# L1's last block attended in two halves of its heads, L0's first queries stacked by products, and the large loads issued behind L0's keys

## The chip, the cores and the metric

The kernel runs on the 8 cores of one Trainium2 chip. Each core computes the same program on its own share: the batch has 4 sequences, and two cores share one of them. The metric is the device time of the slowest core in microseconds; the program ends when the last core has stored its rows. The engines are TensorE (PE; PEld is its weight load), VectorE (DVE), ScalarE (ACT), GpSimd (POOL) and SyncE (SP), which here only issues DMAs.

## What is computed

Four layers follow one another on x of 4 x 512 x 128. L0 and L1 attend a context of 154 keys with 8 heads of 16 and 16 heads of 8; L0 then runs a recurrence over the 512 tokens. L2 has causal self-attention (L2S), attention over the context (L2X) and an MLP; L3 is causal attention over the context with 16 heads of 64. Cut to what matters:

```
# L0
x = residual + mha(layernorm(x), layernorm(context))
u = (layernorm(x) @ W_in.T + b_in) @ Bmat
def step(s, u_t):
    s = silu(s @ A.T) + u_t
    return s, s
x = x + scan(step, 0, u) @ Cmat + mean(program_probs) @ W_prog.T + b_prog
# L1
x = layernorm(x + softmax(q @ k.T / sqrt(8)) @ v @ W_o.T + b_o)
# L2: self-attention, cross-attention, MLP;  L3: cross-attention with a causal mask
```

## The kernel before

A core holds all 512 tokens of its sequence in four blocks of 128 (NB = 4) for L0 and L1 and for the keys of L2S, and its own 256 tokens, every second one, in two tiles (NT = 2) for L2 and L3. `make_plan` writes one list of steps; every engine walks the same list and does its part of each step, so the list is the order of work on every engine. Nothing is moved at run time; semaphores only make an engine wait.

The list has three stages. The **prelude** normalises context and x, makes L0's keys and the queries of block 0 (the first 128 tokens), attends that block and makes the recurrence's input for it. The **scan** is one step per token: a product with A (65 rows, one column), a SiLU on ScalarE, then the next product. Between its products TensorE has free time, and a queue of items, one per step, puts there the attention of L0's other blocks, L1's blocks 0 to 2, L2S and L2X of tile 0; exponentials come in bursts, since SiLU and Exp are in different tables of ScalarE. `first` is the list for the first 128 steps, and begins with empty items. The **tail**, behind the last scan step, does L1's block 3, L2S, L2X, the MLP and L3 of tile 1 as `main`, with the MLP and L3 of tile 0 `beside` it; the table TAIL says behind which item of `main` how many items of `beside` and how many fillers stand. A filler (`warm`) is a product of zeros with 512 columns, which keeps TensorE busy.

Scores need an exact maximum. Queries and keys are therefore cut into three bf16 parts, and PRODUCTS = 6 pairs of parts are stacked on 96 rows, so that one bf16 product gives the full score. There are two ways to the stack. By DMA (`split`): the parts are stored in `parts_dram` and loaded again on other rows (lines 764 to 786). By products (`stack` line 923 on): 24 products with a matrix of zeros and ones, the places, put the parts on their rows in PSUM; ScalarE copies the first four groups of heads and DVE the other four. Before the change L0's queries and keys go by DMA, and the tail's queries of L1, L2S and L2X by products. The places are loaded in the middle of the scan, into the buffer that held L0's queries.

One attention (`run`) goes: maxima (`max`: one product of scores, one DVE reduction, in two banks by turns; 3 of them for L0, 8 for L1), `negmax` (four small DVE operations), `negmaxT` twice (the maxima as further rows of the stack), then one `score` per unit with an exponential, and `attend`. A unit "full" holds four heads on 128 keys; the unit "left" holds the last 26 keys of all heads, and its `attend` has fp32 products with 128 columns of weights. `run` takes the left unit first. `halves`, used for L2S in the tail, takes the maxima, negmax and rows of the first half of the heads, scores these, and puts the maxima of the second half between; its left unit is last. After that `attended_out` copies the bank, `weigh` transposes it, `attendedT` turns it back, and `back` is the output projection.

In the rows a tile's layer number is left out: `L_keys` is L0_keys, L1_keys or L3_keys. The fills are GpSimd's memsets of constants; L0's three stand behind the statistics of blocks 1 to 3. Lines 759 to 802 are SP's stores and loads.

## Time and profile before

| | us |
|---|---|
| median of three runs | 503.14 (500.9 to 505.58) |
| the profiled execution | 502.05 |
| its span, slowest core (core 4) | 499.9 |
| spans of the other cores | 496.6 to 497.7 |
| TensorE busy | 452.6 |
| VectorE busy | 193.1 |
| ScalarE busy | 156.5 |
| GpSimd busy | 28.2 |

The busy time of TensorE holds the fillers (1012 products, 245.6 us), so it does not say that TensorE is the bound. The chain of work that ended last is on TensorE for 81% of the span, on VectorE for 8%, on ScalarE for 4%. Between first and last instruction the page has 499.9 us; some 2 us of the profiled execution lie around them.

### The profile page before, as it was taken

How to read it: one execution, taken by the hardware profiler on the slowest of the kernel's cores; microseconds unless marked ns; L12 is line 12 of the kernel's file. 1: busy time of each engine (PE TensorE's matmuls, PEld its weight loads, DVE VectorE, ACT ScalarE, POOL GpSimd, SP SyncE). 2: the span in 40 equal slices, each digit the busy share in tenths (PEclk: the TensorE clock that was granted, in tenths of full speed). 3: DMA queues.
4: the chain of work that ended last, by engine and by line, in shares of the span. 5: the costliest groups of instructions: out<-in, count | busy, mean ns of one | idle time of the engine just before them, and what ended most of it. 6: DMA issues, size and time to landing. Idle time of an engine off the chain costs nothing.

```text
span 499.9 us, 9581 instructions; the slowest of 8 cores (496.6 to 499.9 us)
## 1 busy us (share of the span) xinstructions
PE 452.6 (91%) x3780; PEld 253.3 (51%) x3780; DVE 193.1 (39%) x575; ACT 156.5 (31%) x629; POOL 28.2 (6%) x60
## 2 busy tenths in 40 slices
PE   0388999999999999999999999999978889889996
PEld 0143455554445554445545554456545534447885
DVE  2545244432241620242513144512464783443632
ACT  1012325422335233335222623372333015123220
POOL 2207300000000000000000000000000000000000
PEclk9998999999999999999999999999999999979999
DMA  4493300300100020100020002000000100000000
GB/s 116 88 247 127 96 1 1 71 12 0 33 1 1 17 63 1 34 1 1 16 49 1 2 17 49 0 2 1 17 17 2 31 1 1 1 2 1 0 7 7
DMA packets 24388, 14.23 MB, mean 28 GB/s; under 512 B 20786, under 2 KB 23346, under 8 KB 24082
## 3 DMA queue, kind: packets, MB, share of 16 engines
q1 hardware_dynamic: 24056, 12.89, 10.0%
q10 hardware_dynamic: 288, 0.73, 0.5%
q8 instruction: 31, 0.51, 0.4%
q14 instruction: 13, 0.11, 0.1%
HBM read 10.19 MB, written 3.42 MB: 27 GB/s over the span
## 4 chain that ended last, share of the span: by engine, by line
PE 81%; DVE 8%; issue 5%; ACT 4%; DMA 1%; POOL 1%; DVEq 0%; POOLq 0%; ACTq 0%
PE bank L882 78%; DVE negmax L1476 2%; ACT L1267 1%; DMA context<-in_context 1%; ACT probs L1246 1%; POOL rstd L866 1%; PE bank L1117 1%; PE bank L914 1%; DVE stats L1335 1%; PE bank L1132 1%; DVE normed L1349 0%; PE bank L1201 0%; ACT L1246 0%; DVE parts L1295 0%; DVE normedT L1387 0%
## 5 line engine op out<-in xcount | busy, mean ns | idle before, releaser
L882 PE MATMUL bank<-warm_columns,warm_weights 128*128 128x128 bf16 (+2 forms) x1012 | 245.6, 311 | 3.0 <-ACT probs L1246 2.2
L882 PEld LDWEIGHTS bank<-states_and_inputs,params 128*65 128x65 f32 x1022 | 100.3, 135 | 127.0 <-ACT states_and_inputs L1267 117.1
L1267 ACT ACTIVATE states_and_inputs<-bank 64x1 f32<-64x1 f32 x511 | 83.9, 164 | 199.8 <-PE bank L882 199.8
L882 PE MATMUL bank<-states_and_inputs,params 128*65 128x1 f32 x1022 | 140.5, 206 | 0.9 <-ACT states_and_inputs L1267 0.6
L882 PEld LDWEIGHTS bank<-warm_columns,warm_weights 128*128 128x128 bf16 x1012 | 90.1, 113 | 14.8 <-issue 5.5
L1476 DVE TENSOR_REDUCE negmax<-bank 128x2 f32<-128x320 f32 (+4 forms) x100 | 53.4, 549 | 67.8 <-PE bank L882 67.5
L1246 ACT ACTIVATE probs<-bank 128x512 f32<-128x512 f32 x64 | 37.1, 596 | 30.5 <-PE bank L882 29.8
L866 POOL TENSOR_TENSOR rstd<-rstd 128x1 f32<-128x1 f32 (+2 forms) x19 | 11.3, 592 | 415.9 <-DVE rstd L1340 415.9
L882 PE MATMUL bank<-L_queries,L_keys 102*128 102x128 bf16 (+4 forms) x224 | 23.8, 250 | 2.0 <-DVE L_queries L1431 1.6
L882 PE MATMUL bank<-L_keys,L_queries 96*128 96x160 bf16 (+2 forms) x96 | 24.4, 330 | 1.0 <-DVE negmax L1476 0.7
L882 PEld LDWEIGHTS bank<-L_queries,L_keys 102*128 102x128 bf16 (+4 forms) x224 | 17.8, 127 | 9.4 <-issue 2.7
L1492 DVE COPY attended<-bank 128x512 f32<-128x512 f32 (+1 forms) x10 | 5.9, 585 | 39.6 <-PE bank L882 39.6
L882 PE MATMUL bank<-consts 128*128 128x512 bf16 (+3 forms) x56 | 18.3, 326 | 0.0
L1431 DVE CAST L_queries<-bank 3x512 bf16<-3x512 f32 (+1 forms) x14 | 9.8, 697 | 16.2 <-PE bank L882 16.2
L1509 DVE RECIPROCAL reciprocals<-bank 128x16 f32<-128x16 f32 (+2 forms) x20 | 4.4, 218 | 26.7 <-PE bank L1117 13.4
L1542 DVE TENSOR_TENSOR residual<-bank,residual 128x128 f32<-128x128 f32 (+1 forms) x10 | 3.2, 318 | 29.1 <-PE bank L882 29.1
L882 PEld LDWEIGHTS bank<-L_keys,L_queries 96*128 96x128 bf16 (+1 forms) x96 | 10.9, 130 | 5.8 <-DVE negmax L1476 2.6
L1492 DVE COPY L_attended<-bank 128x512 f32<-128x512 f32 x2 | 1.4, 692 | 27.1 <-PE bank L882 27.1
L882 PE MATMUL bank<-L2S_keys,L2S_queries 96*128 96x512 bf16 x24 | 9.1, 384 | 2.3 <-issue 1.2
L882 PE MATMUL bank<-consts,negmax_parts 128*6 128x128 bf16 (+2 forms) x98 | 10.1, 232 | 0.7 <-issue 0.7
L914 PE MATMUL bank<-params,normed 128*128 128x128 f32 x12 | 3.3, 340 | 8.2 <-DVE normed L1349 8.2
L1307 DVE TENSOR_SCALAR L_keys<-bank,params 64x160 f32<-64x160 f32 x16 | 6.1, 383 | 10.3 <-PE bank L882 10.2
(170 smaller groups left out, 422.1 us busy)
## 6 DMA issues: line engine op xcount, KB each, us to landing
params<-in_params SPq DMA_DIRECT2D x1, 2125.0 KB, 16.9
parts_dram<-parts SPq DMA_DIRECT2D x10, 192.0 KB, 2.2
params<-in_params SPq DMA_DIRECT2D x1, 1670.0 KB, 11.4
L2S_keys<-parts_dram SPq DMA_DIRECT2D x8, 96.0 KB
parts_dram<-parts SPq DMA_DIRECT2D x3, 240.0 KB, 2.5
consts<-in_consts SPq DMA_DIRECT2D x1, 672.0 KB, 17.8
parts_dram<-parts SPq DMA_DIRECT2D x1, 576.0 KB, 3.2
L_queries<-parts_dram SPq DMA_DIRECT2D x1, 576.0 KB
```

Of the source, the lines that this page charges most:

```text
L866: nc.gpsimd.tensor_tensor(RS[0:p, 1, at:at + n], RS[0:p, 0, at:at + n], RS[0:p, 2, at:at + n], ALU.pow).then_inc(rstd_ready, 1)
L882: return nc.tensor.matmul(out, lhsT, rhs, start=start, stop=stop, skip_group_check=True)
L914: ins = nc.tensor.transpose(G0[:, b * C:(b + 1) * C], rows, ident())
L1117: ins = nc.tensor.transpose(G0[:, p * 128:(p + 1) * 128], OS[side][:, p * C:(p + 1) * C], ident())
L1132: nc.tensor.transpose(G1[:, 0:C], CTK[:, side, :], ident()).then_inc(g1_full, 1)
L1246: nc.scalar.activation(out, SBK[st.u % 2][:, 0:w], ACT.Exp).then_inc(p_ready, 1)
L1267: nc.scalar.activation(ZU[0:S, t:t + 1], SCAN[0:S, t:t + 1], ACT.Silu).then_inc(silu_ready, 1)
L1307: return nc.vector.tensor_scalar(out, in_, scale, bias, ALU.mult, ALU.add)
L1335: ins = nc.vector.bn_stats(ST[0:p, at + b, :], src[0:p, first + b, :])
L1431: nc.vector.tensor_copy(*negmax_rows(st)).then_inc(g0_free if st.args[-1] else g1_free, 1)
L1476: nc.vector.tensor_reduce(NMX[:, slot, h0:h0 + n_h], MB[i][:, 0:n_h * n].rearrange("p (h n) -> p h n", h=n_h), AXX, ALU.max, negate=True). ...
L1492: nc.vector.tensor_copy(OS[side][:, 0:n], OB[i][:, 0:n]).then_inc(o_free, 1)
```

## The change

Four things change, and two tables are written anew.

- **L0's first queries.** The queries of block 0 are stacked by products, not by DMA; for that the places have a buffer of their own and are loaded at the start, behind x and the first constants. L0's rows get the order of the other layers, so that L0's keys and its other queries are loaded in two pieces of 48 rows.
- **Large loads.** The parameters of the later layers and what goes with them are issued behind L0's keys (the first split), not behind its first queries.
- **Prelude's order.** It is written as a main list with values, blocks 1 to 3 and their queries beside it, by the table PRELUDE. L0's three fills stand behind the statistics of block 0. In the scan L0's blocks 1 to 3 begin two steps later.
- **L1's last block** is attended by `halves`, not `run`. TAIL is written anew (77 entries, before 76).
- The scratch for dynamic DMAs is given as 8192.

```diff
-    4: (0, 3), 5: (0, 2), 6: (1, 0), 8: (1, 0), 12: (0, 1), 14: (0, 1), 15: (2, 1), 17: (1, 0), 19: (1, 0),
...
+    4: (0, 3), 5: (0, 2), 6: (1, 0), 7: (0, 1), 10: (1, 0), 11: (0, 2), 15: (1, 1), 16: (0, 1), 17: (2, 0),
...
-    emit(norm("c", 0, CB) + norm("x", 0, 1) + [later("ctx_turn", g0=1), later("biases"), later("operand", L0)] +
-         key_prep(L0) + [turn(L0, "x", 0, 1), project(L0, "q", "x", 0, 1, "act")] + norm("x", 1, rest) +
-         [turn(L0, "x", 1, rest)] + value_prep(L0) + [warm] * 4)
...
+    main = norm("c", 0, CB) + norm("x", 0, 1) + [later("ctx_turn", g0=1), later("biases"), later("operand", L0)] + key_prep(L0) + \
+        [turn(L0, "x", 0, 1), project(L0, "q", "x", 0, 1, "stack")] + stack(L0, 0) + [None] + run([(L0, 0)]) + [back(L0, 0, 1), None]
+    main += state_input(0, 1)
+    beside = [item for item in value_prep(L0) + norm("x", 1, rest) + [turn(L0, "x", 1, rest), later("prebias", "L0bo", "x", 0, NB, xd=1),
+              later("probs"), project(L0, "q", "x", 1, rest, "dve")] if item]
+    merge(main, beside, PRELUDE)
...
-    first = PAUSE + [None] * 8 + [x for b in range(1, NB) for x in slow_maxima(L0, b)] + \
+    first = PAUSE + [None] * 10 + [x for b in range(1, NB) for x in slow_maxima(L0, b)] + \
...
-        if t == 2 * C:
-            add("places")
...
-    main = second(last, "stack") + PAUSE + run([(L1, last)]) + [back(L1, last, 1), None] + \
+    main = second(last, "stack") + PAUSE + halves(L1, last) + [back(L1, last, 1), None] + \
...
-        PLACE = QS[L0].rearrange("p g n -> p (g n)")[:, 0:3 * 8 * STACK].rearrange("p (i n) -> p i n", i=3 * 8)
+        PLACE = sb("places", [128, 3 * 8, STACK], BF16)
...
+            sp.dma_start(PLACE[:, :, :], places_dram.rearrange("p (i n) -> p i n", i=3 * 8)).then_inc(places_in, 16)
...
-                    for a in range(layer.per_tile):
-                        half = dram.rearrange("i (a d g) n -> a i d g n", a=layer.per_tile, d=layer.hd)[a]
+                    for a in range(2):
+                        half = dram.rearrange("i (a d g) n -> a i d g n", a=2, d=8)[a]
...
-                    if st.sp == 1:
+                    if st.sp == 0:
...
-                    if st.ln in (2, 3):
+                    if st.ln in (1, 3):
...
+                    parameters(f"{layer.name}wv")
...
+                    dve.wait_ge(bias_ready, 1)
...
-    nc = bacc.Bacc("TRN2", target_bir_lowering=False, num_devices=CORES)
+    nc = bacc.Bacc("TRN2", target_bir_lowering=False, num_devices=CORES, dynamic_dma_scratch_size=8192)
```

What the new order is shows best on three places. First TensorE in the prelude, from block 0's queries' projection on; before (`warm_columns` are fillers, `L_keys,L_queries` maxima, `consts,negmax_parts` the rows of the maxima):

```order
L882 MATMUL bank<-normedT,params 128x128
L914 MATMUL bank<-params,normed 128x128 x3
L882 MATMUL bank<-params,ctx_operand 128x128
L882 MATMUL bank<-params,ctx_operand 32x32 x4
L882 MATMUL bank<-warm_columns,warm_weights 128x512 x4
L882 MATMUL bank<-L_keys,L_queries 128x160 x8
L882 MATMUL bank<-warm_columns,warm_weights 128x512 x4
L882 MATMUL bank<-consts,negmax_parts 3x128 x8
L882 MATMUL bank<-L_queries,L_keys 32x128 x8
```

and now:

```order
L885 MATMUL bank<-normedT,params 128x128
L885 MATMUL bank<-params,ctx_operand 128x128
L885 MATMUL bank<-warm_columns,warm_weights 128x512
L885 MATMUL bank<-params,ctx_operand 32x32 x4
L885 MATMUL bank<-warm_columns,warm_weights 128x512 x3
L885 MATMUL bank<-parts,places 96x128 x24
L885 MATMUL bank<-warm_columns,warm_weights 128x512
L885 MATMUL bank<-L_keys,L_queries 128x160 x3
L885 MATMUL bank<-warm_columns,warm_weights 128x512
L885 MATMUL bank<-L_keys,L_queries 128x160 x5
L885 MATMUL bank<-warm_columns,warm_weights 128x512 x6
```

The 24 products that stack the queries are new, a filler parts the maxima, six fillers instead of four follow, and the three transposes of blocks 1 to 3 have left this place (they stand between the scores).

Second SP's DMAs, from the first store of parts on; before:

```order
L771 DMA parts_dram<-parts 128x6x160
L785 DMA L_keys<-parts_dram 96x1280
L771 DMA parts_dram<-parts 128x6x128
L780 DMA L_queries<-parts_dram 96x8x128
L788 DMA params<-in_params 128x3340
```

and now, from the load of the places on:

```order
L768 DMA places<-in_places 128x2304
L778 DMA parts_dram<-parts 128x6x160
L792 DMA L_keys<-parts_dram 48x1x1280 x2
L795 DMA params<-in_params 128x3340
L798 DMA L_keys<-in_ones 6x16x160
L798 DMA L2X_keys<-in_ones 6x16x160
```

The store and load of block 0's queries are gone, the keys come in two pieces, and the parameters follow them at once.

Third TensorE in the tail, at L1's last block, before, from the MLP of tile 0 on (`normedT_own` is its first layer, `mlp_hidden` its second; `64x128` is the left unit's scores, `128x128` with `L_queries,L_keys` a full unit's, four products each):

```order
L882 MATMUL bank<-normedT_own,params 128x128 x4
L882 MATMUL bank<-L_keys,L_queries 128x320 x4
L882 MATMUL bank<-params,mlp_hidden 128x128 x4
L882 MATMUL bank<-warm_columns,warm_weights 128x512
L882 MATMUL bank<-consts,negmax_parts 6x128 x4
L882 MATMUL bank<-warm_columns,warm_weights 128x512
L882 MATMUL bank<-consts,negmax_parts 6x128 x4
L882 MATMUL bank<-L_queries,L_keys 64x128 x8
L882 MATMUL bank<-warm_columns,warm_weights 128x512
L882 MATMUL bank<-L_queries,L_keys 128x128 x8
L882 MATMUL bank<-probs_left,L_values_left 128x128 x4
L914 MATMUL bank<-params,normed_own 128x128
```

and now:

```order
L885 MATMUL bank<-normedT_own,params 128x128 x4
L885 MATMUL bank<-params,mlp_hidden 128x128 x4
L885 MATMUL bank<-warm_columns,warm_weights 128x512
L885 MATMUL bank<-consts,negmax_parts 6x128 x4
L885 MATMUL bank<-L_queries,L_keys 128x128 x4
L885 MATMUL bank<-L_keys,L_queries 128x320
L885 MATMUL bank<-warm_columns,warm_weights 128x512
L885 MATMUL bank<-L_keys,L_queries 128x320 x2
L885 MATMUL bank<-L_queries,L_keys 128x128 x4
L885 MATMUL bank<-L_keys,L_queries 128x320
L885 MATMUL bank<-warm_columns,warm_weights 128x512
L885 MATMUL bank<-probs,L_values 16x128 x8
```

The MLP's products now stand ahead of the first rows of the maxima, the first unit's scores stand ahead of the last four maxima, and the left unit's scores come after these rows.

## Rows read from the trace of the kernel before

**Rows 1.** Page of the slowest core, its first line
```profile
span 499.9 us, 9581 instructions; the slowest of 8 cores (496.6 to 499.9 us)
```

**Rows 2.** Answer on the line of the scan's SiLUs, core 4: count, ns min/median/max, first and last start
```profile
L1267 ACT ACTIVATE states_and_inputs<-bank x511: 164/164/167, 45.6 to 362.9; 64x1 f32<-64x1 f32 x171
```

**Rows 3.** Timeline of the prelude, core 4: start us, us, engine, line, operation
```profile
15.08 0.79 PE L882 MATMUL bank<-normedT,params 128*128 128x128 f32 x2 [2.20 <-DVE normedT L1387]
...
17.72 0.38 SPq L771 DMA_DIRECT2D parts_dram<-parts  x1
...
20.55 0.70 SPq L780 DMA_DIRECT2D L_queries<-parts_dram  x1
...
23.92 1.89 PE L882 MATMUL bank<-warm_columns,warm_weights 128*128 128x512 bf16 x4
...
25.68 0.67 PEld L882 LDWEIGHTS bank<-L_keys,L_queries 96*128 96x128 bf16 x6 [0.79 <-issue]
```

**Rows 4.** Timeline, stacking by products in the tail, core 4
```profile
365.57 0.35 DVE L1307 TENSOR_SCALAR projected<-bank,scaled_bias 128x128 f32<-128x128 f32 x1 [0.58 <-PE bank L882]
...
367.20 1.51 PE L882 MATMUL bank<-parts,L_queries 128*96 128x128 bf16 x24 [1.24 <-issue]
...
368.08 0.59 ACT L1214 ACTIVATE L_queries<-bank 96x512 bf16<-96x512 f32 x1 [5.06 <-PE bank L882]
...
368.75 0.69 DVE L1404 CAST L_queries<-bank 96x512 bf16<-96x512 f32 x1
```

**Rows 5.** Timeline of core 7, score stage of the prelude
```profile
31.11 0.62 PE L882 MATMUL bank<-L_queries,L_keys 99*32 99x128 bf16 x12 [0.79 <-DVE L_queries L1431]
...
33.34 0.61 PE L882 MATMUL bank<-warm_columns,warm_weights 128*128 128x512 bf16 x2
```

**Rows 6.** Timeline of core 4, maxima and scores of the prelude
```profile
26.31 1.69 DVE L1476 TENSOR_REDUCE negmax<-bank 128x3 f32<-128x480 f32 x3 [1.40 <-PE bank L882]
...
28.66 0.17 DVE L1301 TENSOR_TENSOR negmax_parts<-negmax_rest,negmax_parts 128x8 bf16<-128x8 f32 x1
...
31.27 1.50 PE L882 MATMUL bank<-L_queries,L_keys 99*32 99x128 bf16 x16 [0.79 <-DVE L_queries L1431]
...
34.82 0.42 DVE L1492 COPY attended<-bank 128x256 f32<-128x256 f32 x1 [3.60 <-PE bank L882]
```

**Rows 7.** Normalisation by its tile, and GpSimd's fills of L0's values
```profile
L1349 DVE TENSOR_SCALAR normed<-residual,mean_var,rstd x5: 344/346/1270, 10.7 to 39.8; 128x128 f32<-128x128 f32 x5
...
19.83 1.08 POOL L817 MEMSET L_values_left<- 128x256 f32 x5
```

**Rows 8.** Stretches (last two columns DMA share, GB/s), and timeline at L0's queries
```profile
42.00:43.00 1.00, 1.00 (x4) 0.36 (x4) 0.00 (x0) 0.45 (x2) 0.83 (x4) 0.67 0.09 38
...
55.50:56.00 0.50, 0.50 (x5) 0.21 (x6) 0.00 (x0) 0.16 (x1) 0.00 (x0) 1.00 1.10 349
...
57.00:57.50 0.50, 0.50 (x5) 0.22 (x4) 0.00 (x0) 0.16 (x1) 0.00 (x0) 1.00 0.19 44
...
397.50:398.00 0.50, 0.50 (x11) 0.50 (x10) 0.00 (x0) 0.50 (x1) 0.00 (x0) 1.00 0.43 96
...
52.93 0.64 SPq L780 DMA_DIRECT2D L_queries<-parts_dram  x1
...
58.29 0.37 PE L882 MATMUL bank<-L_keys,L_queries 96*128 96x160 bf16 x3
```

**Rows 9.** Timeline, L1's last block in the tail, core 4
```profile
372.00 1.14 ACT L1272 ACTIVATE mlp_hidden<-bank,params 128x128 f32<-128x128 f32 x4 [2.03 <-PE bank L882]
...
372.14 1.79 DVE L1476 TENSOR_REDUCE negmax<-bank 128x2 f32<-128x320 f32 x4 [0.16 <-PE bank L882]
...
376.70 0.41 PE L882 MATMUL bank<-L_queries,L_keys 102*64 102x128 bf16 x8 [0.79 <-DVE L_queries L1431]
...
378.05 1.11 PE L882 MATMUL bank<-probs_left,L_values_left 128*128 128x128 f32 x8
...
381.55 0.69 DVE L1492 COPY attended<-bank 128x512 f32<-128x512 f32 x1 [1.41 <-PE bank L882]
```

More of the change, by code:

```diff
@@ L152 @@
 TAIL = {
[9 rows of a table removed]
[10 rows of a table added]
+PRELUDE = {
+    0: (0, 1), 4: (0, 2), 6: (0, 1), 7: (0, 1), 13: (1, 1), 14: (1, 0), 15: (2, 3), 18: (0, 1), 19: (0, 1),
+    21: (0, 1), 23: (0, 5), 28: (1, 0), 37: (1, 1), 38: (0, 2), 39: (0, 2), 41: (0, 2), 43: (0, 1), 45: (0, 1),
+    47: (1, 1), 49: (1, 0)}
 def make_plan():
@@ L234, in split @@
         add("split", layer, what, first, n, loads[slot], sp=1)
-        loads[slot] += 3 if what == "k" and not layer.own_keys and layer.per_tile == 2 else layer.per_tile
+        loads[slot] += 3 if what == "k" and not layer.own_keys and layer.per_tile == 2 else 2
         for b in range(first, first + n) if what == "q" or layer.own_keys else [0]:
@@ L424, in emit, with merge @@
                 item()
+    def merge(main, beside, table):
+        for k, item in enumerate(main):
+            n_beside, n_warm = table.get(k, (0, 0))
+            emit([item] + beside[:n_beside] + [warm] * n_warm)
+            beside = beside[n_beside:]
+        assert not beside
     def table(function):
@@ L573, in make_plan @@
     beside = [item for item in mlp(0) + wide(0) if item]
-    for k, item in enumerate(main):
-        n_beside, n_warm = TAIL.get(k, (0, 0))
-        emit([item] + beside[:n_beside] + [warm] * n_warm)
-        beside = beside[n_beside:]
-    assert not beside
+    merge(main, beside, TAIL)
     return plan, dict(count)
@@ L765, in _ @@
                     layer, what, first, n, loaded = st.args
-                    w, s, rows = width(layer, what, n), st.sp % SLOTS, STACK // layer.per_tile
+                    w, s, rows = width(layer, what, n), st.sp % SLOTS, STACK // 2
                     at = PARTS_AT[s]
@@ L867, in _ @@
                                             ALU.pow).then_inc(rstd_ready, 1)
[L868 removed]
+                    if st.ln in (1, 3):
                         pool.wait_ge(rstd_ready, st.ln + 1)
[L870 removed]
+                        for name in FILLS[EARLY:EARLY + 3] if st.ln == 1 else FILLS[EARLY + 3:]:
                             fill(name)
```

10 lines of the change are left out of this document (1 added, 9 removed), and 17 rows, old and new, of the table TAIL.

## Prediction, made before the changed kernel ran

> **What bounds the kernel now.** I read the page first, then the chain of waits, then the timeline by stretches. The profiled execution took 502.05 us, 499.9 of them between its first and last instruction [rows 1]. It has three parts. A prelude attends block 0 of L0 and ends at the first scan step. The scan is 511 steps, each a small product, a SiLU and the next product; its SiLUs start between 45.6 and 362.9 us [rows 2]. The tail runs from there to 499.9. The chain of waits goes through all three one after the other, so a microsecond saved in the prelude or in the tail is saved at the end, provided that the scan's steps stay the same. They do: in the order of instructions the scan has the same steps and bursts, L0's items only come two steps later, and the load of the places is gone.
>
> In the prelude the reader should see a transfer. The product that makes block 0's queries runs at 15.08; their parts are stored at 17.72; the load that stacks them is issued at 20.55; the weights of the first maxima product are loaded at 25.68 [rows 3], and it starts at 25.71. Four fillers (products of zeros) stand before it from 23.92, but its wait for the stack ends last: its weight load stands 0.79 us idle behind the filler's. So about 10 us go from one product to the next that uses its result.
>
> **The change, part by part. First the queries by products.** The same step stands in the tail, with its prices [rows 4]: DVE's affine copy 0.35 us, four DVE instructions for the parts (between 365.92, where the affine copy ends, and 367.20, where the products start), 24 products in 1.51 us, ScalarE's copy of one half 0.59, DVE's copy of the other 0.69. In the prelude the clock is low: there four 512-column products took 1.89 us [rows 3] against 0.61 for two on a core whose clock had risen [rows 5]. I take the 24 products at 2.6 us. Laid out on the old times: project ends 15.87, affine copy 16.24; in the new order L0's values (0.3) stand ahead of the parts, so parts are ready at 18.2. The first half writes bank G0, which the copies of the left values hold until about 18.9, so stacking runs 18.9 to 21.5. A filler follows, and the first maxima product starts at about 21.95, not 25.71. It also needs L0's keys. They land at about 20.5 by my estimate, so they do not decide.
>
> Then DVE decides. The statistics and normalisation of blocks 1 to 3 stand ahead of the copy of the second half (about 22.65 then), and three reductions (1.69 us [rows 6]) and four small operations of about 0.2 on the maxima follow: they end at 25.2 where before the last of them started at 28.66 [rows 6] and ended at 28.83, 3.6 us earlier. From there to the first score product it was 2.4 us (to 31.27 [rows 6]), of which four slow fillers held 0.6. Now six fillers stand there, from about 24.0. At the low clock they take 6 x 0.47 = 2.8 us (1.89 / 4 each), and the score comes at 28.6, 2.7 us earlier. At the high clock they take half, 1.4, and end with the maxima: score at 26.6, 4.7 us earlier. I take the high clock: TensorE is almost without a gap from 15 to 22 in the new order, while before it had long idle stretches until 23.9.
>
> The score stage to the copy of what is attended took 3.55 us on core 4 (31.27 to 34.82 [rows 6]) and about 2.4 on core 7, whose clock had risen (31.11 to 33.34 and the copy [rows 5]). With the transposes of blocks 1 to 3 now inside it (0.3 at the high clock, 0.9 at the low), I take 2.5 to 2.8, so another 0.8 saved on cores like 4 and a loss of 0.3 on cores like 7: 0.3 on average. One filler less before the second product of the state input gives 0.2 to 0.3. GpSimd's fills of L0's values move from behind blocks 1 to 3 to behind block 0, beside DVE's normalisation of block 0. That normalisation takes 344 ns alone and took 1270 once, when a large fill lay beside it [rows 7]; the fills that move take 1.08 us for five [rows 7]. I charge 0.5, between nothing and 0.9. Sum of the prelude: -4.7 - 0.3 - 0.3 + 0.5 = -4.8, between -1.8 (low clock: -2.7, +0.6 for the transposes, -0.2, +0.5) and -6.5.
>
> The Trainium skill ("SBUF — State Buffer", section "SBUF: two separate sides") says that GpSimd and a VectorE operation in a two-port mode take a pair of ports in turn, each for a whole instruction. By it the wait is the length of the fill it meets. The trace agrees where it has a case: 1270 less 344 ns.
>
> **The large loads** start behind L0's keys, three microseconds earlier, and the 576 KB of places are read at the start. Nothing waits for either: context and x are ahead of the places in the same queue. I cost them at nothing; what hides the places is the 8 us until keys are stored.
>
> **L0's loads in two pieces.** Keys and queries of L0 now go in two loads of 48 rows instead of one of 96. What that does shows in L2S's keys, which already go so: DMA share 0.43 and 96 GB/s, against 1.10 and 349 GB/s in the load of L0's queries [rows 8]. For the keys it does not matter (120 KB each, and the store that lay beside them is gone). For the queries of blocks 1 to 3 (576 KB) it does: issued at 52.93, the last of them came in between 57.0 and 57.5, and their first use is at 58.29 [rows 8], a slack of 1.0. At 100 to 130 GB/s 590,000 bytes take 4.5 to 5.9 us instead of some 3, so they land at 59.3 to 60.7 on the old time axis; the new first use is two steps later. A step is 317 / 511 = 0.62 with the bursts in it; I take 0.53 for a plain one, so 59.35. The scan would wait 0 to 1.4 us; I take 0.5.
>
> The skill ("DMA: Bandwidth & Descriptors", section "Why a DMA increments its semaphore by 16 and not by 1") has a rule for this: the number of engines is the largest one up to 16 that divides the slowest dimension on both sides. Rows split as 6 parts by 8 features would get 6 of 16. The share of 0.43 is near 6/16, so the trace agrees. By it alone this load would take 16/6 times as long as before, some 6 us rather than 5.
>
> **L1's last block in halves.** Before: eight reductions (four in 1.79 us [rows 9]), one set of negmax operations, both halves' rows, score from 376.70, left unit first; the attended copy starts at 381.55 [rows 9]. Now: four reductions, negmax, score of unit 0 and 1, four more reductions, negmax, units 2 and 3, the left unit last. First half: reductions start about 0.3 later, because normed_own stands ahead; negmax is ready at 373.0. But TensorE's order has mlp1 and mlp2 of tile 0 ahead of its transposition. mlp1 ends at 372.3, the GELUs take 1.14 [rows 9], mlp2's last product ends at 373.85. So the rows are stacked at 375.0 and unit 0 scores at 375.1, 1.6 earlier than 376.70. Second half: four reductions from 375.65 to 377.4, negmax to 378.2, product 0.4, DVE copy 0.70: unit 2 scores at 379.35. Then three exponentials of 0.6 to 381.65, and the left unit's eight weight loads and products, 1.11 [rows 9], which used to lie beside the exponentials: pv_done at 382.85 instead of 381.5. That is **+1.3**.
>
> Further on: L3's first maxima product and its reduction now stand ahead of the projection of L2S's last keys (+0.3), whose transfer decides when L2S's maxima start. Fillers are thinned where L2S's second half scores and before transposes (three between two scores, one before negmaxT: -0.5), and L3's negmax leaves the way of the residual (-0.15). L3's first score unit gets in front of attendedT of L2X (+0.3). I take 0 for the four together, -1.5 to +1.5.
>
> **Sum:** -4.8 + 0.5 + 1.3 + 0 = -3.0. On the profiled execution that is 502.05 - 3.0 = 499.05, on the median of the runs before (503.14) it is 500.1. I say 499.4.
>
> **The rivals.**
> *A. L1's halves pay too.* For it: the first score is 1.6 us earlier and fewer units are left after the last maximum. Against it: the left unit is last and mlp2 stands in between. If the tail as a whole saves 1 instead of losing 1.3, the sum is -5.3: 496.75. Chance 0.2.
> *B. The clock rises late in the prelude.* For it: before it stayed low through a stretch with few gaps (the fillers from 23.92 still took 0.47 each). Then the prelude gives -1.8 and the sum is 0.0: 502.05. Chance 0.14.
> *C. The change does not do what it says:* keys and places in one queue hold the first maxima until about 25. The point is a landing after 22; for it speaks only that two pieces use fewer engines. Sum about +1: 503.2. Chance 0.07.
> *D. The other side, slower:* the scan waits for L0's queries. The SP queue gives them their store behind the large loads; each microsecond of lateness beyond 59.35 is one of the scan. It decides against the change from 4 us of lateness, and costs over 1% at 9: landing at 68 instead of 60. The large loads were all but in at 42 (DMA share 0.09 [rows 8]) and start earlier now, so this needs a rate far under that of rows 8. If 9 late: 508. Chance 0.04.
> Forecast: 0.55.
>
> **How the numbers follow.** A run can tell about 1% (5 us) from no change. On the two bases 1% less is 497.0 to 498.1. Faster: A 0.18, and 0.17 of the forecast, where the prelude gives its full 6.5: 0.35. Slower by over 1%: D, and a small share of C and B with a bad tail: 0.05. Same: 0.60. Range 495.5 to 503: low end the prelude in full and the tail at -1, high end B and C.
>
> **What would show each step.** First maxima product at about 22 and first score at 26 to 27 (28 or more: B). First SiLU near 40.7 instead of 45.6. SiLUs of the scan spread over 317 us plus the wait of TensorE at the first L0 maxima of block 1. In the tail, attended copy of L1 some 18.5 us plus 1.3 behind the last SiLU, where mlp2 ahead of the rows of the first half shows as TensorE idle. I am wrong if the scan's length moves by more than 1.5 us, or the L1 stage gets shorter.

## Result: slower by 1.1%, and the profile after

| | before | after |
|---|---|---|
| median, us | 502.27 (500.9 to 505.58, 4 runs) | 507.73 (505.9 to 510.24, 4 runs) |
| ratio | | 1.0114, 95% interval 1.0083 to 1.0146 |
| the profiled execution, us | 502.05 | 506.49 |
| its slowest core's span, us | 499.9 | 504.4 |
| mean of its eight spans, us | 497.6 | 500.9 |

The change costs 5 to 6 us where a gain of 3 was forecast. The page's first line, answering to [rows 1], and the list of the cores:

```profile
span 504.4 us, 9611 instructions; the slowest of 8 cores (497.9 to 504.4 us)
```

```profile
core 0: 502.5 us, clock 0.976
...
core 3: 498.9 us, clock 0.979
core 4: 497.9 us, clock 0.983
...
core 7: 504.4 us, clock 0.970
```

Of the kernel before, the same list:

```profile
core 4: 499.9 us, clock 0.990
...
core 7: 497.4 us, clock 0.993
```

Two things are to be seen. The granted clock is lower on every core now (0.969 to 0.983, before 0.990 to 0.997). And core 4, the slowest before and the one on whose times the prediction was summed, became 2 us faster, while core 7 became 7 us slower. The time counts the slowest core.

**Where the time lies.** The scan's SiLUs, the line that answers to [rows 2], on cores 3, 4 and 7 (median duration, then first and last start):

```profile
L1271 ACT ACTIVATE states_and_inputs<-bank x511: 164/166/168, 38.4 to 359.6; 64x1 f32<-64x1 f32 x171
```
```profile
L1271 ACT ACTIVATE states_and_inputs<-bank x511: 164/164/167, 39.5 to 356.2; 64x1 f32<-64x1 f32 x171
```
```profile
L1271 ACT ACTIVATE states_and_inputs<-bank x511: 164/164/166, 44.0 to 363.8; 64x1 f32<-64x1 f32 x171
```

With the same line on every core of both kernels, means over the eight cores:

| us | before | after | difference |
|---|---|---|---|
| to the first SiLU | 44.8 (43.7 to 45.6) | 42.2 (38.4 to 45.0) | -2.6 |
| the scan | 317.5 (317.1 to 317.8) | 318.4 (316.7 to 321.4) | +0.9 |
| last SiLU to the end | 135.4 (134.4 to 136.9) | 140.3 (138.9 to 141.5) | +5.0 |

The prelude gains 6 us on some cores and nothing on others, the scan gets longer on three, and the tail is 5 longer on average, on no core as short as before.

**The start.** VectorE's first operation on x, core 3, after and then before:

```profile
9.57 0.29 DVE L1339 BATCH_NORM_STATS2 stats<-residual 128x6 f32<-128x128 f32 x1 [2.18 <-DMA residual<-in_x]
```
```profile
8.36 0.29 DVE L1335 BATCH_NORM_STATS2 stats<-residual 128x6 f32<-128x128 f32 x1 [1.11 <-DMA residual<-in_x]
```

x lands later now. Its last packet ends at 10.05 on the mean of the eight cores, before at 8.54; the packets of the places lie between 6.6 and 12.8. VectorE works in the order of the list, so everything behind this operation shifts: the store of the keys' parts is issued at 14.95 to 16.74 (mean 15.8), before at 13.44 to 14.82 (mean 14.3). The prelude begins 1.5 us late.

**The prelude, core 7 and core 3.** Rows of the timeline that answer to [rows 3] and [rows 6]: the keys' load, the stacking by products, the first maxima product, six fillers, the first score. Core 7:

```profile
18.90 1.66 SPq L792 DMA_DIRECT2D L_keys<-parts_dram  x2
...
20.26 2.76 PE L885 MATMUL bank<-parts,places 128*96 128x128 bf16 x24
...
20.60 0.52 SPq L795 DMA_DIRECT2D params<-in_params  x1
...
24.91 0.38 PE L885 MATMUL bank<-L_keys,L_queries 96*128 96x160 bf16 x3 [1.55 <-DMA L_keys<-parts_dram]
...
26.70 2.72 PE L885 MATMUL bank<-warm_columns,warm_weights 128*128 128x512 bf16 x6 [0.34 <-DVE negmax L1481]
...
31.02 0.62 PE L885 MATMUL bank<-L_queries,L_keys 99*32 99x128 bf16 x12 [0.79 <-DVE L_queries L1436]
```

Core 3, the first maxima product, the fillers and the first score:

```profile
22.19 0.38 PE L885 MATMUL bank<-L_keys,L_queries 96*128 96x160 bf16 x3 [0.54 <-DMA L_keys<-parts_dram]
...
23.98 1.46 PE L885 MATMUL bank<-warm_columns,warm_weights 128*128 128x512 bf16 x6 [0.34 <-DVE negmax L1481]
...
26.76 0.62 PE L885 MATMUL bank<-L_queries,L_keys 99*32 99x128 bf16 x12 [0.79 <-DVE L_queries L1436]
```

Core 3 is the forecast to 0.3 us. On core 7 the first maxima product waits 1.55 us for the keys, whose last packet ends at 24.06 (21.44 on core 3), and then the same six fillers take 2.72 us, not 1.46. Stretches of core 7 show why (last three columns: granted clock, DMA share, GB/s):

```profile
24.00:26.00 2.00, 0.81 (x7) 0.49 (x7) 0.75 (x3) 0.00 (x0) 0.00 (x0) 1.00 1.03 354
26.00:28.00 2.00, 1.61 (x6) 0.68 (x7) 1.65 (x6) 0.00 (x0) 0.00 (x0) 0.64 1.07 327
28.00:30.00 2.00, 2.00 (x11) 0.88 (x10) 0.00 (x0) 0.03 (x1) 0.00 (x0) 0.51 0.92 213
```

TensorE is busy for 0.81 of 2 us, and from 26.6 on it gets 1.2 GHz instead of 2.4. Between the two cores lie 1.5 us already at the keys' issue (x landed 1.4 later on core 7), 2.7 at the maxima and 4.3 at the score.

**The scan, core 3.** L0's other queries, their load and their first use (it answers to the last two rows of [rows 8]), and two stretches behind it:

```profile
45.67 1.54 SPq L787 DMA_DIRECT2D L_queries<-parts_dram  x2
...
53.48 0.37 PE L885 MATMUL bank<-L_keys,L_queries 96*128 96x160 bf16 x3 [1.14 <-issue]
```
```profile
50.00:55.00 5.00, 3.83 (x35) 2.00 (x34) 0.66 (x1) 1.16 (x7) 0.00 (x0) 1.00 0.22 66
56.00:60.00 4.00, 4.00 (x27) 2.34 (x26) 1.19 (x5) 1.00 (x6) 0.00 (x0) 0.50 0.00 0
```

The queries' last packet ends at 53.07, and TensorE waits 1.14 us. Then the clock is at half from 55.3 to 68.9: 27 products in 4 us where the kernel before had 38 at full rate. The scan is 4 us longer, of which the wait is 1.2. (On cores 6 and 7 it is the same, less long: the clock is at half for 6.8 us there.)

**The tail, core 3,** rows that answer to [rows 9]: the GELUs, mlp2, the first half's score, the second half's reductions, its scores, the left unit, the copy of what is attended. The last SiLU ends at 359.8.

```profile
369.05 1.15 ACT L1276 ACTIVATE mlp_hidden<-bank,params 128x128 f32<-128x128 f32 x4 [2.29 <-PE bank L885]
...
369.56 1.17 PE L885 MATMUL bank<-params,mlp_hidden 128*128 128x128 f32 x8 [0.55 <-ACT mlp_hidden L1276]
...
372.06 0.40 PE L885 MATMUL bank<-L_queries,L_keys 102*128 102x128 bf16 x4 [0.79 <-DVE L_queries L1436]
...
372.63 1.79 DVE L1481 TENSOR_REDUCE negmax<-bank 128x2 f32<-128x320 f32 x4 [0.63 <-PE bank L885]
...
376.53 0.62 PE L885 MATMUL bank<-L_queries,L_keys 102*128 102x128 bf16 x8 [0.79 <-DVE L_queries L1436]
...
377.61 0.41 PE L885 MATMUL bank<-L_queries,L_keys 102*64 102x128 bf16 x8 [0.46 <-ACT probs L1250]
...
380.17 0.69 DVE L1497 COPY attended<-bank 128x512 f32<-128x512 f32 x1 [0.59 <-PE bank L885]
```

The copy comes 20.35 us behind the last SiLU, on all cores of the kernel before 18.53. On the cores whose clock falls inside this stage it is 21.6 to 22.4. The stage from 9 to 18 us behind the last SiLU on core 3, after and then before (first columns: length, TensorE busy):

```profile
368.80:377.80 9.00, 5.64 (x63) 3.42 (x64) 5.43 (x19) 4.67 (x10) 0.42 (x1) 1.00 0.01 3
```
```profile
371.10:380.10 9.00, 7.27 (x82) 4.64 (x81) 5.07 (x16) 6.04 (x12) 0.55 (x1) 1.00 0.00 1
```

And core 7 of the changed kernel, in stretches:

```profile
376.00:380.00 4.00, 2.92 (x34) 1.53 (x34) 2.70 (x10) 1.19 (x2) 0.00 (x0) 1.00 0.01 2
380.00:384.00 4.00, 2.90 (x34) 1.51 (x35) 2.06 (x7) 1.68 (x3) 0.55 (x1) 0.69 0.01 4
384.00:388.00 4.00, 3.79 (x14) 2.49 (x14) 1.06 (x3) 0.00 (x0) 0.00 (x0) 0.50 0.00 0
```

In the first of these TensorE is busy for 2.9 of 4 us, and the clock is at half from 381.5 to 391.8. All eight cores have such a stretch somewhere between 374 and 395 now; before none had one.

### The profile page after: what moved, and what is told of

Its sections match the earlier page's. It is cut to its first block, busy times and chain, and to the rows that moved or that the text cites. A ratio compares the mean times of both kernels' runs of the same rounds, so it can differ in the third digit from the quotient of the medians.

```text
span 504.4 us, 9611 instructions; the slowest of 8 cores (497.9 to 504.4 us)
## 1 busy us (share of the span) xinstructions
PE 457.3 (91%) x3795; PEld 257.5 (51%) x3795; DVE 195.6 (39%) x581; ACT 155.5 (31%) x627; POOL 28.1 (6%) x60
## 4 chain that ended last, share of the span: by engine, by line
PE 79%; DVE 7%; DMA 5%; issue 4%; ACT 3%; POOL 1%; SPq 0%; DVEq 0%; POOLq 0%; ACTq 0%
PE bank L885 76%; DMA residual<-in_x 2%; DVE negmax L1481 1%; ACT L1271 1%; DMA parts_dram<-parts 1%; PE bank L1121 1%; DMA L_keys<-parts_dram 1%; ACT probs L1250 1%; PE bank L917 1%; POOL rstd L869 1%; DMA L2S_queries<-parts_dram 1%; PE bank L1136 1%; DVE parts L1299 0%; PE bank L1205 0%; DVE L_queries L1436 0%
## 5 line engine op out<-in xcount | busy, mean ns | idle before, releaser
L885 PE MATMUL bank<-warm_columns,warm_weights 128*128 128x512 bf16 (+2 forms) x1003 | 249.0, 316 | 10.1 <-DMA params<-in_params 6.8
L885 PEld LDWEIGHTS bank<-states_and_inputs,params 128*65 128x65 f32 x1022 | 102.2, 138 | 126.8 <-ACT states_and_inputs L1271 117.0
L1436 DVE CAST L_queries<-bank 6x512 bf16<-6x512 f32 (+1 forms) x15 | 10.4, 697 | 19.1 <-PE bank L885 19.1
L1514 DVE RECIPROCAL reciprocals<-bank 128x16 f32<-128x16 f32 (+2 forms) x20 | 4.3, 217 | 26.6 <-PE bank L1121 13.7
L885 PE MATMUL bank<-parts,places 128*96 128x128 bf16 x96 | 8.6, 266 | 2.6 <-issue 2.4
L885 PEld LDWEIGHTS bank<-parts,places 128*96 128x96 bf16 x96 | 7.9, 161 | 4.7 <-issue 4.7
L885 PE MATMUL bank<-L2S_queries,L2S_keys 102*128 102x128 bf16 x96 | 9.2, 219 | 1.3 <-DVE L2S_queries L1436 0.8
```

The lines of the kernel that those rows point to most:

```text
L885: return nc.tensor.matmul(out, lhsT, rhs, start=start, stop=stop, skip_group_check=True)
L1436: nc.vector.tensor_copy(*negmax_rows(st)).then_inc(g0_free if st.args[-1] else g1_free, 1)
L1514: link(nc.vector.reciprocal(REC[:, 0:n], w[:, :, layer.hd]))
```

## Experiments

Each run lists the span of each core, so that a mean over the cores (what the work costs) stands beside the slowest core (what is timed). Both are averaged over the runs that went into the ratio, and their differences are to the runs of the kernel before on the same chip (498.2 and 500.7 for e1 to e4; 497.7 and 499.6 for e5 to e8; 498.2 and 500.8 for e9 to e12). The changed kernel itself (500.8 and 505.8) is set against the first pair; times of different chips are compared only through such differences.

| kernel | ratio (95%) | mean core | slowest core |
|---|---|---|---|
| changed kernel | 1.0114 (1.0083 to 1.0146) | +2.5 | +5.2 |
| e1 new prelude, old tail | 1.0006 (0.9976 to 1.0036) | -1.7 | +0.6 |
| e2 old prelude, new tail | 1.0070 (1.0047 to 1.0092) | +4.0 | +3.5 |
| e3 keys' load alone | 1.0051 (1.0016 to 1.0085) | +1.5 | +3.0 |
| e4 one piece | 0.9980 (0.9964 to 0.9997) | -1.0 | -0.9 |
| e5 one piece, old tail | 0.9900 (0.9873 to 0.9927) | -5.1 | -4.7 |
| e6 only L1's halves | 1.0099 (1.0068 to 1.0129) | +4.2 | +5.0 |
| e7 halves, gaps filled | 1.0101 (1.0054 to 1.0147) | +3.0 | +4.2 |
| e8 = e1, fillers at the keys | 0.9989 (0.9964 to 1.0013) | -2.3 | -0.5 |
| e9 = e10, large loads behind the keys | 0.9911 (0.9884 to 0.9938) | -5.0 | -4.7 |
| e10 = e1, scan's wait removed | 0.9970 (0.9949 to 0.9991) | -3.2 | -1.2 |
| e11 = e7, mlp2 later | 1.0037 (1.0020 to 1.0055) | +2.5 | +1.5 |
| e12 = e5, a gap filled | 0.9857 (0.9828 to 0.9886) | -6.7 | -7.1 |

**e1 and e2: which part loses.** e1 puts the old tail back:

```diff
-    main = second(last, "stack") + PAUSE + halves(L1, last) + [back(L1, last, 1), None] + \
+    main = second(last, "stack") + PAUSE + run([(L1, last)]) + [back(L1, last, 1), None] + \
-TAIL = {...}    # the changed one
+TAIL = {...}    # the one of before
```

> The changed kernel with the tail of before (L1's last block attended in one piece, the table of the tail as before); prelude and scan as changed. Theory T (the tail lost 4 to 5 us on every core and the prelude's gain is missing on the slowest cores): last SiLU of the slowest core at about 364 as in the changed kernel, from there to the end 134.5 to 137 instead of 139 to 141.5, so about 502 us, 4 to 5 below the changed kernel and level with before. Rival R (the loss is made in the prelude and the scan, where the granted clock now falls, and the tail only shows it): the tail stays at 139 or more and the time at 505 or more.

e2 makes the opposite edit in the kernel before.

> The kernel before with only the changed tail (L1's last block in two halves, and the new table of the tail). Theory T: last SiLU at 361 to 363 as before, tail 139 to 141.5, so about 506.5 us, slower than before by 4 to 5. Rival R: tail at 134.5 to 137 and 502 us.

Both came out as theory T had them: 502.96 us and 506.10. The tails took 134.3 to 135.9 in e1 and 136.9 to 141.8 in e2. The means add up: -1.7 and +4.0 are +2.3, measured +2.5. The slowest cores of the two (+0.6 and +3.5) add up to less than +5.2: the changed kernel's cores lie further apart (standard deviation over the cores of a run 3.0, before 1.5), and part of its loss is that spread. e1 shows it alone: it saves 1.7 on the mean core and nothing in the time.

**e3 and e4: why the prelude's gain is not there.** e3 makes SP wait for the keys before it issues the large loads:

```diff
                     if st.sp == 0:
+                        wait(sp, stacked[0], 32)
                         sp.dma_start(par[2][:, :], params_dram[2][:, :]).then_inc(par_in[2], 16)
```

> The changed kernel with one wait more on the SP queue: the large loads start when L0's keys have landed, not behind their issue. Theory T1 (the large load of parameters shares the engines with the keys' second piece and stretches it): keys in by about 22 to 23 on every core, first maxima at 23 or earlier on all of them, no half-rate piece at 25 to 31, last SiLU of the slowest core some 3 us earlier, about 503 us. Rival T2 (the pieces of 48 rows alone make the keys late): first maxima still at 25 to 26 on half of the cores, 506 to 507 us.

e4 gives L0 its loads of 96 rows back (block 0's stacked queries keep the row order of the other layers, which the keys no longer have, so block 0 of L0 is computed from rows that do not match; the work is the same):

```diff
-        loads[slot] += 3 if what == "k" and not layer.own_keys and layer.per_tile == 2 else 2
+        loads[slot] += 3 if what == "k" and not layer.own_keys and layer.per_tile == 2 else layer.per_tile
-                    for a in range(2):
-                        half = dram.rearrange("i (a d g) n -> a i d g n", a=2, d=8)[a]
+                    for a in range(layer.per_tile):
+                        half = dram.rearrange("i (a d g) n -> a i d g n", a=layer.per_tile, d=layer.hd)[a]
```

> The changed kernel with L0's keys and queries loaded in one piece of 96 rows again. T2 (pieces of 48 rows make both loads slow): keys land 1.6 us after their first packet on every core, first maxima near 22.6, no wait of the scan 14 us behind its start and no half-rate piece after it, last SiLU of the slowest core at 358 to 360 instead of 363.9: 501 to 503 us. T1 (the load of parameters is what stretches the keys): first maxima stay at 24 to 26 on some cores, only the scan's wait goes: 504 to 505 us.

Both theories hold a part. The keys are 96 packets of 2560 bytes in the trace's records; from the first one's start to the last one's end they took, over the eight cores:

| | us |
|---|---|
| changed kernel, two pieces, parameters beside them | 2.3 to 4.3 |
| e3, two pieces alone | 2.3 to 2.9 |
| e4, one piece, parameters beside it | 1.3 to 1.8 |

The Trainium skill ("DMA: Bandwidth & Descriptors", "Why a DMA increments its semaphore by 16 and not by 1") lets the slowest dimension set the number of engines, and for a piece of 6 parts by 8 rows that gives 6 instead of 16; 2.7 times the time is an estimate from it. On the number the trace agrees: the two pieces are followed by 12 packets of 4 bytes, the one piece of e4 by 16, and by the same section each engine in use posts one. The time is not 2.7 times: it is about 1.6 times for the keys where they are alone.

The packets are only a part of the lateness. The keys landed at 19.3 before and land at 23.2 now, on the mean core. Of these 3.9 us, 1.5 are the later store. Two issues take 1.66 us of SP's queue where one took 0.34, and the first packet starts 1.65 us behind the first issue instead of 0.97: 0.7. The packets take 2.4 us alone (e3) and not 1.5: 0.9. The remaining 0.8 come with the parameters beside them.

The first maxima product came at 21.5 to 23.9 in e3, at 21.0 to 23.8 in e4, and at 22.2 to 25.7 in the changed kernel; no core of either had the clock at half between 24 and 34, of the changed kernel's five had. e3's wait of 1.59 us at the keys on its core 7 is still there:

```profile
22.95 0.38 PE L886 MATMUL bank<-L_keys,L_queries 96*128 96x160 bf16 x3 [1.59 <-DMA L_keys<-parts_dram]
```

e3 came out at 505.19, 2 above what T1 said; the scan's wait, up to 1.2 us and priced by e10 below, stays in it; e4 at 501.54, as T2 said. Its cores lie at 494 to 500 on average.

**e5: the prelude as it was meant.** The edits of e1 and e4, and for block 0 places whose columns are in the order of the 96 rows, in a buffer that L1's queries use later:

```diff
+        PLACE0 = QS[L1].rearrange("p g n -> p (g n)")[:, 0:3 * 8 * STACK].rearrange("p (i n) -> p i n", i=3 * 8)
-                            ins = mm(bank[0:STACK, j * C:(j + 1) * C], PLACE[:, 8 * i + 4 * half + j, :], CUT[:, i, :], start=i == 0)
+                            ins = mm(bank[0:STACK, j * C:(j + 1) * C],
+                                     (PLACE0 if layer is L0 else PLACE)[:, 8 * i + 4 * half + j, :], CUT[:, i, :], start=i == 0)
```

> The changed kernel with L0's keys and queries loaded in one piece of 96 rows (L0's places have their columns in the order of those rows, and lie where L1's queries come later) and with the tail of before. Theory (pieces of 48 rows took the prelude's gain away, the tail's 4 us are separate): first SiLU at 39 to 42 on every core, scan 317 to 318, tail 134.5 to 137; mean span of the cores 493 instead of 498.2 before, slowest core 496, so about 498 us, ratio 0.990 to 0.993. Rival (part of the prelude's gain is lost elsewhere, by the clock that now falls in prelude and scan whatever the pieces are): 500 to 502 us, ratio 0.996 or more.

496.88 us, ratio 0.990: as the theory had it, 1 us lower than its number (the kernel before is 0.9 lower on this chip too). The first SiLU stands at 39.1 to 40.7 (mean 40.0, before 44.8), the scan takes 316.4 to 317.7. On core 0:

```profile
17.17 0.34 SPq L792 DMA_DIRECT2D L_keys<-parts_dram  x1
...
20.42 0.37 PE L886 MATMUL bank<-L_keys,L_queries 96*128 96x160 bf16 x3
...
22.45 0.38 PE L886 MATMUL bank<-L_keys,L_queries 96*128 96x160 bf16 x3 [1.45 <-DVE L_queries L1410]
```

On this core and five others no wait for the keys is left, and the product of the second half waits for VectorE's copy, as the prediction had it. On cores 1 and 4 TensorE still waits 1.0 and 0.3 us for the keys, and it costs nothing: VectorE decides, and the first score comes 11.7 us behind the issue of the store on all eight cores. Before it was 16.5, in the changed kernel it is 11.7 to 15.7.

The 4.7 us by which the prelude is shorter are a sum of three. The store is still 1.4 later than before, since the places are still loaded at the start; from the store to the first score it is 4.7 shorter, and from there to the first SiLU 1.4 (12.6 instead of 14.0). In the traces of the nine kernels that load the places at the start the store is issued at 15.7 to 16.1 on the mean core, in those of the five others at 14.3 to 14.7. No run took this load alone away, so what the prelude would gain without it is not shown.

**e6 and e7: L1's halves.** e6 is the kernel before with `halves(L1, last)` for `run([(L1, last)])` and a table that is the changed one for items 0 to 41 and the old one, one item later, from there. e7 fills the gaps of that stage in the same table:

```diff
-    20: (2, 1), 23: (0, 1), 27: (0, 1), 35: (3, 0), 38: (1, 0), 41: (0, 2),
+    20: (2, 1), 21: (0, 3), 23: (0, 1), 24: (0, 1), 25: (0, 1), 27: (0, 2), 30: (0, 2), 31: (0, 3), 35: (3, 0),
+    36: (0, 2), 38: (1, 0), 41: (0, 2), 42: (0, 2), 44: (0, 1),
```

> The kernel before with L1's last block in halves; the table of the tail is the changed one up to what is attended in L1, and the one of before (shifted by one item) from there on. Theory H (the halves themselves are the loss: 1.8 us to what is attended, and the half-rate piece that the gaps of this stage bring): tail 137 to 139.5 against 134.5 to 137, mean span 2 to 3.5 above before, about 505.5 us. Rival F (the thinned fillers and the moved items further on are the loss): mean span at most 2 above before with no half-rate piece between 375 and 395, 503.5 to 504.5 us.

> As e6, with 16 more fillers in the gaps of the L1 stage (before the first score, between the reductions, before the second half's negmax product, behind the attending products). Theory C (the clock falls because of the gaps): no half-rate piece between 375 and 395 on nearly all cores, and mean span 1 to 1.5 below e6. Rival (the fillers stand in the way more than they keep): mean span as e6 or above.

e6 costs what e2 costs (+4.2 and +4.0 on the mean core, more than the 2 to 3.5 expected): the halves are the whole loss, and the rest of the rewritten tail is about nothing. Core 7 of e6 and of e7, the same stretch:

```profile
380.00:384.00 4.00, 4.00 (x22) 2.65 (x22) 1.40 (x3) 0.00 (x0) 0.00 (x0) 0.50 0.01 4
```
```profile
380.00:384.00 4.00, 3.15 (x42) 2.07 (x42) 1.72 (x7) 1.68 (x3) 0.55 (x1) 1.00 0.03 6
```

In e7 no core has the clock at half between 374 and 395, and the mean core is 1.2 faster than in e6, as theory C said. The fillers have a price: the copy of what is attended comes 21.68 behind the last SiLU on every core, where the three cores of e2 whose clock stays up have it at 20.71. Both ways the halves lose. e7's ratio is not below e6's; its four runs lie between 503.0 and 509.0 and cannot tell 1 us.

**e8: cover the wait for the keys.**

```diff
-    ..., 15: (2, 3), 18: (0, 1), 19: (0, 1), ...
+    ..., 15: (2, 3), 18: (0, 7), 19: (0, 1), ...
```

> The changed kernel with the tail of before (as e1) and six more fillers ahead of L0's first maxima product, where TensorE waits for the keys. Theory C: no half-rate piece at 24 to 34 any more, the cores whose keys land late reach the first SiLU some 3 us earlier, those whose keys land early lose 0.5 to 1; slowest core of a run about 499.5 instead of 501.2, 501.5 us. Rival: the clock falls later instead, the slowest core stays at 501 and the time at 503.

501.44. Set against the kernel before on its own chip it is 0.7 below e1 on the mean core and 1.0 on the slowest, and the two intervals overlap. In the one trace of each, one core of eight has the clock at half in that place (two in e1), and the cores whose keys land behind 24 us (four, in e1 three) reach the first SiLU 26.6 us behind the store, in e1 27.7: 1 us earlier, not 3. Two cores fall to half in the scan, behind its wait, for 13.6 and 17.1 us (scans of 321.3 and 322.3); in e1 two fell for 3.4. The theory is not shown for the place, and the rival has a point: the next gap is a chance of its own.

**e9 and e10: the two places, with the pieces left as they are.** e9 is e1 with e3's wait and with L0's maxima six steps later in the scan; e10 has only the latter.

```diff
-    first = PAUSE + [None] * 10 + [x for b in range(1, NB) for x in slow_maxima(L0, b)] + \
+    first = PAUSE + [None] * 16 + [x for b in range(1, NB) for x in slow_maxima(L0, b)] + \
```

> The changed kernel with the tail of before, pieces of 48 rows kept, the large loads behind the landing of L0's keys (as e3) and L0's maxima in the scan six steps later. Theory (all that the pieces cost goes through two waits: TensorE's for the keys while the parameters come in beside them, and the scan's for block 1's queries): mean span near e5's 492.6 plus 0.7 for the keys' slower load, scan 316.5 to 318 on every core, slowest core 496, about 498 us. Rival (waits elsewhere or the granted clock without a wait): slowest core 499 or more, 501 us.

> As e1 (the changed kernel with the tail of before) with L0's maxima in the scan six steps later, so that the queries of blocks 1 to 3 are in before they are used. Theory: no pause of the scan some 14 us behind its start, no half-rate piece at 55 to 73, scan 316.5 to 318 on every core instead of up to 320; mean span 0.7 below e1's 496.6, slowest core 1 below its 501.2, about 502 us; the spread from the late keys stays. Rival (the half-rate pieces in the scan come from what lies before it): they stay.

e9 has e5's gain: 497.32, -5.0 and -4.7. So the pieces cost through these two places and what the clock does behind them, and an order of the issues is as good as the wide load. The wait for the keys is not gone in e9 (up to 1.3 us), but they land at 21.4 to 22.8 and the first score comes 11.7 us behind the store on all eight cores, as in e5. e10 has scans of 316.8 to 317.8 and no half-rate stretch between 48 and 400 us, and keeps the early one on three cores (first SiLU 42.0 to 44.3 there, 40.2 to 40.8 elsewhere). Its mean core is 1.5 below e1's, twice what was expected.

The scan's wait and the fall of the clock go together in every trace. In the changed kernel, e1, e3 and e8 eight cores waited 0.8 to 1.2 us for these queries, and on all eight the clock was at half within 2 us; no core that waited 0.73 or less had that, nor did any core of e4, e5, e9, e10 and e12, where the wait is gone.

**e11: mlp2 out of the way of the first half.** e7 with this entry of the table moved:

```diff
-20: (2, 1), 21: (0, 3), 23: (0, 1)
+20: (1, 1), 21: (0, 3), 23: (1, 1)
```

> As e7 (kernel before, L1's last block in halves, gaps filled) with the second product of tile 0's MLP behind the first half's first score instead of ahead of its negmax product. As the prediction had it, that product holds the first half's rows back: the first score comes 0.8 earlier (11.9 instead of 12.7 us behind the last SiLU; the table load of ScalarE ends at 11.7), and the copy of what is attended 0 to 0.5 earlier, 19.9 to 20.4, still later than the 18.5 of the kernel before. Rival A (halves pay once nothing stands in their way): copy at 18.5 or earlier and mean span at or below that of before.

The first exponential came 0.5 earlier (12.1 instead of 12.7), and the copy of what is attended not at all: 21.84, against 21.68. What the first half gains is waited for in the second. The expectation of 19.9 to 20.4 missed, and rival A is out: the halves do not pay when their way is free. (Against the kernel before, the mean core is +2.5 in e11 and +3.0 in e7; e11's lower ratio comes mostly from its cores lying closer together, slowest +1.5 against +4.2.)

**e12: the best version, from what the runs showed.** e5 with eight fillers where TensorE waits for block 0's normalisation.

```diff
-    ..., 43: (0, 1), ...
+    ..., 43: (0, 9), ...
```

> As e5 with eight more fillers in the 2.2 us in which TensorE waits for the normalisation behind block 0's attention. If that gap is what brings the half-rate piece at 36 to 43, the piece goes on most cores and the first SiLU comes 8 to 9 us behind the attended copy's transposition on all of them, 1 us earlier than with the piece; mean span 0.5 to 1 below e5's 492.6, 496 us. If not, the piece stays and the time is e5's.

495.71 us, ratio 0.9857: it beats both kernels. Core 4 of e5, then of e12:

```profile
34.00:37.00 3.00, 0.83 (x6) 0.27 (x3) 1.91 (x5) 0.00 (x0) 1.96 (x3) 1.00 0.95 393
37.00:40.00 3.00, 2.41 (x9) 1.07 (x8) 1.35 (x4) 1.65 (x2) 2.60 (x8) 0.87 0.96 396
40.00:43.00 3.00, 3.00 (x19) 1.55 (x18) 2.35 (x4) 0.66 (x4) 2.88 (x3) 0.56 0.24 97
```
```profile
34.00:37.00 3.00, 2.56 (x12) 0.88 (x10) 1.84 (x5) 0.00 (x0) 2.26 (x4) 1.00 0.98 409
37.00:40.00 3.00, 2.41 (x14) 1.22 (x14) 1.57 (x5) 1.81 (x3) 2.66 (x7) 1.00 0.95 394
40.00:43.00 3.00, 3.00 (x24) 1.33 (x24) 2.90 (x5) 0.95 (x6) 2.83 (x4) 1.00 0.21 87
```

The half-rate stretch at 36 to 43 is gone on all eight cores, and from the first reduction to the first SiLU it takes 15.8 us on average instead of 16.8.

## Why the prediction was wrong

The sum was -4.8 + 0.5 + 1.3 + 0 = -3.0; on the mean core it is +2.5 and in the time over +5. Of the 5.5 us between, 2.6 lie in prelude and scan (forecast -4.3, e1 has -1.7) and 2.7 in the tail (forecast +1.3, e2 has +4.0); the rest of the time's loss is the spread between the cores.

- **Queries by products: right up to the first score.** Where the keys do not hold it, in e5, the way from the store to the first score is 4.7 us shorter, forecast 4.7; core 3 of the changed kernel has it too (22.19 and 26.76, forecast 21.95 and 26.6). The stacking itself took 1.7 to 2.8 us (forecast 2.6). That e5's whole prelude gains 4.7 where 4.8 were forecast is luck: it starts 1.4 later, which the sum did not have, and gains 1.4 behind the first score, where the sum had 0.1. The charge of 0.5 for GpSimd's fills was too high: block 0's normalisation took 0.42 us on core 3 instead of 0.34.
- **The places at nothing: failed.** "Nothing waits for either: context and x are ahead of the places in the same queue." x is ahead in the queue, and its packets still end 1.5 us later with those of the places beside them. The first operation on x waits for them, and the whole prelude with it.
- **"It also needs L0's keys. They land at about 20.5 by my estimate, so they do not decide": this step failed.** They landed at 21.4 to 24.8. The three things that make them late were all in the text: the places (1.5 us), the pieces (1.6), which I priced for the queries and dismissed for the keys, and the parameters right behind them (0.8), which I costed at nothing and did not ask what they run beside. It is close to rival C's mechanism, with its point ("a landing after 22") met on six of the eight cores; a chance of 0.07 was far too low. Its price, 4 us of the prelude's gain, was right for the unlucky cores alone.
- **The clock.** The forecast took the high level because TensorE has few gaps from 15 to 22. It rose there, at 19.3 to 23.1, and on five cores fell again after the wait for the keys. This is B with another cause: not a late rise but a second fall. The Trainium skill ("TensorE: Matmul & The Clock Gate", "What's actually happening") has the clock set by how busy TensorE has been recently. The rows agree in that the clock fell behind waits, and a wait cost more than its length: beyond the 1.5 us by which core 7 issues its keys later than core 3, it is 1.2 late at the maxima and 2.8 at the score.
- **The scan's wait for L0's queries: size right, consequence missing.** Forecast 0 to 1.4, taken 0.5. Up to 1.2 was measured. The load's packets took 5.5 to 6.1 us, before 2.5 to 3.0, at the upper end of the forecast 4.5 to 5.9. (The other figure of the prediction, 16/6 of some 3 us, is 8 and not 6; the load came out at twice the time.) But on cores 3, 6 and 7 the clock fell behind the wait, and their scans became 1.5 to 3.8 us longer than the same cores had before. That their clock was already at half at the start of the scan on cores 6 and 7 explains little: so it was on cores 0 and 2, whose scans are 0.0 and 0.5 longer. The sum had no term for the fall.
- **L1's halves: sign right, too small.** Forecast +1.3 at the copy of what is attended; it is +1.8 where the clock stays up until then. The first half's score came 1.4 earlier (forecast 1.6), the second half's 0.4 later than in the working. Missing again is the clock. In the 9 us shown above TensorE is busy for 5.64 instead of 7.27, the clock falls on every core there or soon behind, and on the mean core the copy comes 3.0 later (21.56 against 18.53), the first exponential of L2S 3.8 later.
- **The rest of the tail at 0: right on the mean core** (e6 against e2), within -1.5 to +1.5.
- **One core for eight.** The sum was made on core 4 and carried to the median. The change made the prelude depend on how soon a load lands, which differs by 3 us between the cores of one run, and the slowest core pays. In e1 that turns 1.7 us of gain into nothing.

The range (495.5 to 503) had no case with two of these together. The one case above it, D, was put down to a load that is 9 us late, where 1 us and a fall of the clock do a third of that; that its 508 is near the measured 507.73 is chance.

## What to carry to other kernels

Where TensorE is kept at its high clock by fillers, price a new wait with what comes behind it: here waits of 1 to 2 us cost 2 to 4. A load that nothing waits for is not free either: the places took 1.5 us from a kernel that was waiting for x. When a step is taken off a path, list what now ends last in its place and give each its landing time with the transfers that run beside it, on the slowest core and not on the one that was profiled as slowest before. Cutting one stage in two halves to start earlier helps only when the last unit gets earlier too; if it doesn't, the gaps are all that is bought.

## What the runs showed of the hardware that I had not expected

- A load of 245,760 bytes in two pieces took 2.3 us with nothing large beside it and up to 4.3 with a load of parameters issued right behind; in one piece it took 1.3 to 2.0 even with that load beside it (e4, e5). It is not only slower in pieces but also less able to hold its own. Two issues also start its first packet 0.7 us later than one.
- A load that is issued ahead of another in the same queue is not safe from it: x's packets ended at 10.05 on the mean core with 590,000 bytes of places issued behind it, and at 8.54 without.
- The clock can fall long after a pause is over: in the scan of core 3 the wait ends at 53.5, the clock falls at 55.3 and stays at half until 68.9 with TensorE busy all the time by the record. Why it is 3.4 us on some cores and 17.1 on one core of e8 no run here settles.
